# A first layer reordered with two probability buffers, second-layer values in other banks, heads 8 to 15 centred on GpSimd

### What is the reference?

```python
# layer 0 (4 key/value heads, each used by 4 query heads; rope = rotary embedding)
q, k, v = rope(rms(x) @ Wq), rope(rms(ctx) @ Wk), rms(ctx) @ Wv
p = softmax(q @ k.T / 8 + mask)
x = x + (p @ v) @ Wo
x = x + (silu(rms(x) @ Wgate) * (rms(x) @ Wup)) @ Wdown
# layer 1 (relative positions and segments; 16 key/value heads)
q, k, v, r = x @ Wq, ctx @ Wk, ctx @ Wv, position_encoding @ Wr
s = (q + cb) @ k.T + rel_shift((q + pb) @ r.T) + segment_term(q + sb)
p = softmax(s / 8 - 1e30 * mask)
y = layernorm((p @ v) @ Wo + x)
x = layernorm(relu(y @ W1 + b1) @ W2 + b2 + y)
```

### What does the change do?

- First layer: the queries of batch t + 2 are rotated in step t, a step earlier than before. TensorE begins a step with the transposes of queries and keys of batch t + 1 and both halves of their scores; the projections of t + 2, the down product, the transposes of probabilities of t, the gate and up products, the values, the second layer's queries (batch t - 2, before t - 3) and the output product follow. ScalarE and VectorE are ordered to match.
- Probabilities of the first layer alternate between `P` and a new `P_odd`, and its values between three buffers (before two).
- First-layer transposed probabilities go to banks 6, 7, 0, 1, values to 6 and 7, the second layer's queries to 0 and 1. Second-layer values go to banks 3 and 4 (before 6 and 7), and the second half of its scores is issued right behind the first half of the values.
- In both layers GpSimd adds the negated maximum to heads 8 to 15 (`centre`), and ScalarE takes one exponential of these eight heads together; heads 0 to 7 are as before.
- The scratch space for dynamic DMA is set to 1024.

Core of the diff; in the three `step0` (TensorE, ScalarE, VectorE, in this order) only kept and new lines are shown, the old order stands in the listing above.

```diff
-Q1_BANKS = {B - 3: (0, 1), B - 2: (6, 7), B - 1: (4, 3)}
+Q1_BANKS = {B - 2: (6, 7), B - 1: (4, 3)}
+PT_BANKS = (6, 7, 0, 1)
...
+AV_BANKS = (3, 4)
...
-VA0 = two("VA0", [C, GKV, D])
+VA0 = [sb(f"VA0{n}", [C, GKV, D]) for n in range(3)]
...
+P0 = [P, sb("P_odd", [128, NH, C])]
...
     def transpose_q(f, k):
         pe.wait_ge(a["q_roped"], f + 1)
-        at_least(pe, a["pt_out"], 4 * f)
+        at_least(pe, a["at_out"], 2 * (f - 1))
...
         pe.wait_ge(a["qt_out"], 2 * (f + 1))
         if k == 0:
-            at_least(pe, a["at_out"], 2 * f)
+            at_least(pe, a["pt_out"], 4 * (f - 1))
+            reach("key_out", g["key_out"], issued["key"])
+            reach("q_out", e["q_out"], issued["q"])
         for i in range(4):
...
-                pe.wait_ge(a["q_out"], 2 * upto_last(m + 2))
+                pe.wait_ge(a["s_masked"], 2 * upto_last(m + 2))
+            if n == 2 and s is a:
+                pe.wait_ge(a["q_out"], 2 * upto_last(m + 3))
+            banks, probs = (PT_BANKS, P0[m % 2]) if s is a else (S_BANKS, P)
             for slot in range(4 * n, 4 * n + 4):
-                mm = nc.tensor.transpose(ps[0:C, S_BANKS[n], (slot % 4) * S:(slot % 4 + 1) * S], P[:, slot, :], ident[:, :])
+                mm = nc.tensor.transpose(ps[0:C, banks[n], (slot % 4) * S:(slot % 4 + 1) * S], probs[:, slot, :], ident[:, :])
             mm.then_inc(s["pt_ready"], 1)
...
-            mm = nc.tensor.matmul(ps[half(u), k, :], VA0[p][:, 2 * k + u, :], PT[:, 8 * k + u:8 * k + 8:2, :],
+            mm = nc.tensor.matmul(ps[half(u), 6 + k, :], VA0[m % 3][:, 2 * k + u, :], PT[:, 8 * k + u:8 * k + 8:2, :],
...
-        banks = Q1_BANKS.get(b, (4, 5))
+        banks = Q1_BANKS.get(b, (0, 1))
         if banks == (0, 1):
+            pe.wait_ge(a["pt_out"], 4 * upto_last(step + 1))
+            reach("q_out", e["q_out"], issued["q"])
+            issued["q"] = 2 * (b + 1)
+        elif banks == (6, 7):
             pe.wait_ge(a["at_out"], 2 * B)
-        elif banks == (6, 7):
-            pe.wait_ge(a["pt_out"], 4 * B)
...
-        elif k == 0:
-            pe.wait_ge(e["pt_out"], 4 * (f - 1) + 2)
         else:
-            pe.wait_ge(e["at_out"], 2 * f)
+            pe.wait_ge(e["pt_out"], 4 * (f - 1) + 2 + 2 * k)
...
     def weigh_values1(m, p, k):
         pe.wait_ge(e["v_out"], 2 * (m + 1))
-        pe.wait_ge(e["pt_out"], 4 * m + 3 + k)
+        pe.wait_ge(e["pt_out"], 4 * m + 2 + 2 * k)
+        if k == 0:
+            at_least(pe, e["ht_out"], m - 1)
+            pe.wait_ge(a["x1t_out"], B)
+        else:
+            at_least(pe, e["y_ready"], m)
+        pieces_out()
         for i in range(4):
             for u in range(2):
-                mm = nc.tensor.matmul(ps[half(u), 6 + k, i * S:(i + 1) * S], VA1[p][:, 2 * (4 * k + i) + u, :],
+                mm = nc.tensor.matmul(ps[half(u), AV_BANKS[k], i * S:(i + 1) * S], VA1[p][:, 2 * (4 * k + i) + u, :],
...
+        pe.wait_ge(e["at_out"], 2 * (upto_last(m + 2) - 1) + 1)
...
     def step0(t):
         p = t % 2
         tiles = BD_STEPS.get(t, ()) if t < LAG else ()
...
         if t == -1:
             project_relative((0, 1, 2))
         if active(t + 1):
             transpose_q(t + 1, 0)
             transpose_q(t + 1, 1)
             transpose_k(t + 1)
...
+            scores0(t + 1, 0)
+            scores0(t + 1, 1)
+        if active(t + 2):
+            project(t + 2, p)
+            project_kv(t + 2)
+        if active(t - 2) and t < LAG:
             down0(t - 2, p)
...
         if active(t - 1):
             transpose_normed0(t - 1)
...
+        if active(t):
+            transpose_probs(t, a, range(4))
+        if tiles:
+            pe.wait_ge(a["kt_out"], t + 2)
+            reach("x1t_out", a["x1t_out"], t - 1)
+            reach("hnt_out", a["hnt_out"], t)
+        for n in tiles:
+            positions(n, t, BD_BANKS[n % 2], 2)
         if active(t - 1):
             pieces_out()
             gate_and_up(t - 1)
...
+        if active(t):
+            weigh_values0(t, p, 0)
+            weigh_values0(t, p, 1)
+        if t in KEY_STEPS and t < LAG:
+            project_keys(KEY_STEPS[t], (0, 1), (0, 1))
+        if active(t - 2) and t < LAG:
+            project_q1(t - 2, t)
         if t == 0:
             pieces_out()
             position_biases((0,), 3)
         if active(t):
             project_out0(t)
+        if t in KEY_STEPS and t < LAG:
+            project_keys(KEY_STEPS[t], (2, 3), (0, 1))
         if t == -1:
             project_relative((3,))
             pe.wait_ge(a["kv_out"], t + 3)
...
         if t == 0:
             pieces_out()
             position_biases((1,), 3)
+        if t in (1, 2):
+            pieces_out()
+            reach("xp_ready", a["xp_ready"], t + 1)
+            reach("ht_ready", a["ht_ready"], t)
+            position_biases((t + 1,), 4)
...
         if active(s):
             weigh_values1(s, p, 0)
+        if active(s + 1):
+            scores1(s + 1, 1)
+        if active(s):
+            weigh_values1(s, p, 1)
+        if tiles:
+            pe.wait_ge(e["at_out"], 2 * (s + 1))
         for n in tiles[2:3]:
             positions(n, s + LAG, (4, 3))
-        if active(s):
-            weigh_values1(s, p, 1)
         if active(s - 1) and s < B:
             transpose_normed1(s - 1)
         for n in tiles[3:4]:
             positions(n, s + LAG, (4, 3))
         if active(s + 1):
             values(s + 1, 0)
-        for n in tiles[4:5]:
-            positions(n, s + LAG, (4, 3))
-        if active(s + 1):
-            scores1(s + 1, 1)
-        for n in tiles[5:6]:
+        for n in tiles[4:6]:
             positions(n, s + LAG, (4, 3))
         if active(s + 1):
             rows_and_segments(s + 1)
...
     def exps(f, k, s):
-        act.wait_ge(s["s_max"], 2 * f + k + 1)
-        MX = MX0 if s is a else MX1
-        for n in range(8 * k, 8 * k + 8):
-            last = nc.scalar.activation(P[:, n, :], P[:, n, :], ACT.Exp, bias=MX[:, n:n + 1])
-        last.then_inc(s["p_ready"], 1)
+        probs = P0[f % 2] if s is a else P
+        if k == 1:
+            act.wait_ge(s["s_centred"], f + 1)
+            nc.scalar.activation(probs[:, 8:16, :], probs[:, 8:16, :], ACT.Exp).then_inc(s["p_ready"], 1)
+        else:
+            act.wait_ge(s["s_max"], 2 * f + 1)
+            MX = MX0 if s is a else MX1
+            for n in range(8):
+                last = nc.scalar.activation(probs[:, n, :], probs[:, n, :], ACT.Exp, bias=MX[:, n:n + 1])
+            last.then_inc(s["p_ready"], 1)
...
-        at_least(act, a["pv_ready"], 2 * (f - 1))
+        at_least(act, a["pv_ready"], 2 * (f - 2))
         nc.scalar.activation(KS[:, :], ps[0:C, 2, 0:GKV * D], ACT.Copy, scale=rstd[p][0:C, 1:2])
-        nc.scalar.activation(VA0[p][:, :, :], ps[0:C, 2, GKV * D:].rearrange("c (g d) -> c g d", g=GKV),
+        nc.scalar.activation(VA0[f % 3][:, :, :], ps[0:C, 2, GKV * D:].rearrange("c (g d) -> c g d", g=GKV),
...
     def step0(t):
         p = t % 2
         tiles = BD_STEPS.get(t, ()) if t < LAG else ()
...
+        if t == -1:
+            relative_positions((1,))
         if active(t + 1):
             evict_qt(t + 1, 0)
             evict_qt(t + 1, 1)
             evict_k(t + 1)
...
         if t == 0:
+            relative_positions((2,))
             nc.scalar.activation(DW[:, :], ps[:, 2, 256:256 + NH], ACT.Copy, scale=SCALE).then_inc(g["dw_out"], 1)
...
         if active(t - 1):
             normed(t - 1, 1 - p)
         if active(t + 3) and t > FIRST_STEP + 1:
             split_high(t + 3, 1 - p)
...
+        if active(t + 1):
             exps(t + 1, 0, a)
...
         if active(t + 2):
             evict_q(t + 2, p, 0)
             evict_q(t + 2, p, 1)
...
+        if t == -1:
+            position_products((0, 1))
+        if t == FIRST_STEP + 1:
+            split_high(t + 3, 1 - p)
+        if active(t - 2) and t < LAG:
+            evict_x1(t - 2)
+        if active(t - 1):
+            evict_normed(t - 1)
+        if active(t):
+            evict_probs(t, a, (0, 1))
+        if active(t + 2):
+            evict_kv(t + 2, p)
+        if active(t):
+            evict_probs(t, a, (2, 3))
+        for n in tiles:
+            evict_positions(n, BD_BANKS[n % 2])
         if t == 0:
...
+            position_products((2, 3))
         if active(t - 1):
             tanh(t - 1)
...
+        if active(t):
+            evict_attn(t, a)
+        if t in KEY_STEPS and t < LAG:
+            evict_keys(KEY_STEPS[t], (0, 1), (0, 1))
+        if active(t + 1):
+            exps(t + 1, 1, a)
+        if t in KEY_STEPS and t < LAG:
+            evict_keys(KEY_STEPS[t], (0, 1), (2, 3))
         if t == 0:
...
+            evict_position_biases((0, 1), 3)
+        if t in (1, 2):
+            evict_position_biases((t + 1,), 4)
...
-            evict_attn(s, e, (0,))
+            evict_attn(s, e, (0, 1))
...
-        if active(s + 1) and tiles:
+        if active(s + 1):
             exps(s + 1, 1, e)
```

(125 more changed lines are left out.)

43 lines of the change are left out of this document (4 added, 39 removed).

### What does the profiler show before the change?

How to read it: one execution, slowest core, us unless ns; L and a number is a source line. 1 busy time by engine, 2 the same in 40 slices (tenths; PEclk the granted TensorE clock), 3 DMA queues, 4 the chain that set the end, 5 groups by cost and what they waited for, 6 DMA issues and landing times.

```text
span 347.2 us, 6056 instructions; the slowest of 8 cores (344.3 to 347.2 us)
## 1 busy us (share of the span) xinstructions
PE 295.6 (85%) x2048; PEld 256.9 (74%) x2048; DVE 242.0 (70%) x440; ACT 213.4 (61%) x594; POOL 131.0 (38%) x115
## 2 busy tenths in 40 slices
PE   0886988989898989859788997999998989898873
PEld 0675766858596969559685997888898879797863
DVE  3797397686888888876614878573765784868654
ACT  3488797887858585921624135654778577674841
POOL 0627044271818182830006306051242644445031
PEclk9987698999999999969899898999999999999998
DMA  7996010101026100000635300222450303000000
GB/s 160 279 309 153 0 32 2 32 0 32 3 84 166 46 1 9 0 8 28 268 133 185 100 3 0 102 102 116 192 202 2 107 3 110 0 9 9 3 8 25
DMA packets 14934, 26.23 MB, mean 76 GB/s; under 512 B 5507, under 2 KB 10680, under 8 KB 14776
## 3 DMA queue, kind: packets, MB, share of 16 engines
q1 hardware_dynamic: 14904, 25.84, 23.3%
HBM read 16.54 MB, written 9.29 MB: 74 GB/s over the span
## 4 chain that ended last, share of the span: by engine, by line
PE 57%; DVE 18%; ACT 14%; issue 7%; DMA 1%; SPq 1%; POOL 1%; DVEq 0%; POOLq 0%; ACTq 0%
PE ps L545 9%; ACT P L821 8%; PE ps L513 6%; PE ps L422 5%; PE ps L465 5%; PE ps L568 4%; PE ps L496 4%; PE ps L433 4%; DVE RS L1071 3%; PE ps L355 3%; DVE P L1075 2%; PE ps L476 2%; PE ps L85 2%; DVE QB L1083 2%; DVE T L1095 2%
## 5 line engine op out<-in xcount | busy, mean ns | idle before, releaser
L821 ACT ACTIVATE P<-P,MX 128x77 f32<-128x77 f32 x256 | 67.5, 355 | 0.7 <-DVE MX L1201 0.7
L433 PE MATMUL ps<-ident,P 128*77 128x128 f32 x256 | 35.9, 286 | 15.4 <-DVE P L1075 15.2
L773 ACT COPY PT<-ps 77x512 f32<-77x512 f32 x64 | 34.0, 587 | 18.4 <-PE ps L433 18.4
L433 PEld LDWEIGHTS ps<-ident,P 128*77 128x77 f32 x256 | 29.3, 152 | 19.4 <-DVE P L1075 18.8
L1438 POOL TENSOR_TENSOR T<-segf,DS 128x1232 f32<-128x1232 f32 x8 | 18.1, 2266 | 60.8 <-DVE QT L1211 60.8
L1071 DVE TENSOR_REDUCE RS<-P 128x8 f32<-128x616 f32 x32 | 25.3, 791 | 20.1 <-ACT P L821 20.0
L1075 DVE TENSOR_TENSOR P<-P,RS 128x616 f32<-128x616 f32 x32 | 30.7, 958 | 1.1
L782 ACT COPY AT<-ps 128x512 f32<-128x512 f32 x32 | 18.7, 588 | 19.5 <-PE ps L568 13.2
L1197 DVE TENSOR_TENSOR P<-ps,T 128x616 f32<-128x616 f32 x16 | 12.7, 796 | 23.8 <-PE ps L545 23.8
L1448 POOL TENSOR_TENSOR rs<-ve,halfneg 128x1 f32<-128x1 f32 x16 | 13.9, 881 | 33.4 <-DVE ve L1237 33.4
L1379 POOL TENSOR_TENSOR T<-QE,rope_q 128x1024 f32<-128x1024 f32 x7 | 19.2, 2742 | 11.2 <-ACT QE L830 11.2
(11 more groups left out here) (157 smaller groups left out, 758.1 us busy)
## 6 DMA issues: line engine op xcount, KB each, us to landing
bd_scratch<-ev SPq DMA_DIRECT2D x32, 216.0 KB, 2.6
BD<-bd_scratch SPq DMA_DIRECT2D x8, 848.5 KB, 5.7
w_scratch<-BD SPq DMA_DIRECT2D x1, 1648.0 KB, 7.3
wo<-in_wo_dram SPq DMA_DIRECT2D x2, 512.0 KB, 7.5
WM<-w_scratch SPq DMA_DIRECT2D x1, 616.0 KB, 5.6
P<-in_wq_dram SPq DMA_DIRECT2D x2, 256.0 KB, 4.8
XT<-in_xT_dram SPq DMA_DIRECT2D x8, 64.0 KB
XC<-in_x_dram SPq DMA_DIRECT2D x8, 64.0 KB
```

The lines of the kernel that those rows point to most:

```text
L433: mm = nc.tensor.transpose(ps[0:C, S_BANKS[n], (slot % 4) * S:(slot % 4 + 1) * S], P[:, slot, :], ident[:, :])
L773: nc.scalar.copy(PT[:, 4 * n:4 * n + 4, :], ps[0:C, S_BANKS[n], :].rearrange("c (n q) -> c n q", n=4)).then_inc(s["pt_out"], 1)
L821: last = nc.scalar.activation(P[:, n, :], P[:, n, :], ACT.Exp, bias=MX[:, n:n + 1])
```

### How fast was the old version?

| what | before |
|---|---|
| median of 3 runs | 349.18 us (348.61 to 349.95) |
| the profiled execution's own time | 349.07 us |
| span of its slowest core (core 4) | 347.2 us (all cores 344.3 to 347.2) |
| TensorE matmuls busy | 295.6 us, 85% of the span |
| VectorE busy | 242.0 us, 70% |
| ScalarE busy | 213.4 us, 61% |
| GpSimd busy | 131.0 us, 38% |
| mean granted TensorE clock, core 4 | 0.946 of full speed |
| chain that ended last | TensorE 57%, VectorE 18%, ScalarE 14% |

### What did the forecast say?

Bound by TensorE and the handoffs around it; about 3 us each off steady first-layer steps, tile stretch and second layer, less 1 us for GpSimd's longer queue: 8 us off 349.2, so 341 us, range 332 to 351.

### Faster or slower?

The edit cost 17.2% of the run time.

| what | before | after |
|---|---|---|
| median, 4 runs each | 348.89 us | 409.31 us (408.17 to 409.64) |
| ratio, 95% interval | | 1.172 (1.169 to 1.176) |
| profiled span of the slowest core | 347.2 us | 407.5 us |
| TensorE matmuls busy | 295.6 us | 317.6 us |
| first product of second-layer scores begins at | 202.5 us | 245.7 us |

The change made the kernel 60 us slower: 43 us in the first layer, 17 us in the second. TensorE ran the same 2048 matmuls. Its idle time rose from 51.6 to 89.9 us, and its busy time by 22 us.

What follows compares the result with a forecast made beforehand.

Steps and rivals of the forecast that it cites:

- Both waits should shrink: TensorE's waits for normalised probabilities (15.2 us in 13) and for rotated queries (8.2 us in 7) should both get shorter.
- the steady first-layer steps gain 3 us: First layer: the steady steps lose about 3 us, since most of their idle time returns as the new wait.
- A wait of about 1 us per step before the scores: TensorE waits for one copy of queries and two smaller copies of keys before the scores, roughly 7 us in all.
- The second layer gains 3 us: The second layer gets about 3 us shorter, out of some 8 us idle.
- The additions on GpSimd: Each costs about 1.1 us; one exponential of 0.7 us replaces eight of 2.8, freeing ScalarE of 2.1 us per half.
- the rival named in the prediction: GpSimd's addition delays its own work and slows VectorE, about 0.7 us in sixteen steps: about 353 us; slower, chance 0.16.
- The tile stretch: First-layer stretch with the position tiles: about 3 us shorter, as its 4.3 us wait for rotated queries shortens.

### Why was the prediction wrong?

The prediction was 341 us, 332 to 351; measured were 409.3.

**The main cause.** The first layer's new order cost most: with the second layer put back as it was, the kernel still took 394.2 us against 348.9, 45 of the 60 us. The order closes a loop through the in-order queues. TensorE ends a step waiting for VectorE (the output product for its read of the second layer's queries; in two early steps also the products for the position biases, for its residual sum), and VectorE's first large operation of the next step waits for scores that TensorE can only make after that, with transposes and two sets of copies between. A step took 24.1 us instead of 17.7 with VectorE busy 15.3 and 15.1 us. The loop was opened at three places: the output product's wait removed, GpSimd's product of queries and cosines for the rotation moved forward (no gain of this one alone was seen), and the bias products moved to mid-step. Then the kernel took 391.9 us and the first layer was 18 us shorter, about two fifths of its 43 us.

Most of the other 26 us is not explained, but the traces show where it lies. 20 us are there by the end of the third step: 7.9 at the first residual sum (64.7 us, before 56.8), 6.6 in the step behind it (25.4, before 18.8) and 5.5 in the next two. The fourth to sixth steps together are within 1 us of the kernel before, and the last 5 us come between the last residual sum but one and the second layer's first scores.

Half of the 7.9 us can be seen to arise in the changed kernel's trace. Its ScalarE makes its part of a relative-position table (`relative_positions((1,))`), for which it waits for VectorE, ahead of the first copies of queries and keys; before, this came behind them. The copy of the queries and the first scores before, and the table and the first scores after:

```profile
17.43 1.07 ACT L796 COPY QT<-ps 128x512 f32<-128x512 f32 x2 [2.82 <-PE ps L412]
...
19.41 4.03 PE L422 MATMUL ps<-KT,QT 128*128 128x154 f32 x16 [0.76 <-ACT KT L790]
```

```profile
20.10 1.76 ACT L876 ACTIVATE RB<-ps,se_of,head_of 128x204 f32<-128x204 f32 x4 [4.93 <-DVE RB L1156]
21.73 1.08 ACT L804 COPY QT<-ps 128x512 f32<-128x512 f32 x2
...
23.44 3.95 PE L428 MATMUL ps<-KT,QT 128*128 128x154 f32 x16 [5.19 <-ACT KT L798]
```

The first scores start 4.0 us later. No run moved the table back, so how much of this reaches the end is not shown.

The second buffer of probabilities, the third of values and the new size of the scratch space for dynamic DMA were never run alone. The DMA work itself is the same: 14904 packets and 25.84 MB on the main queue, before and after.

**"Both waits should shrink", and the steady first-layer steps gain 3 us.** This is the step that failed: a steady step became 6.4 us longer (17.7 to 24.1) in place of shorter. The waits for probabilities and for rotated queries did shrink, from 15.2 to 10.4 us and from 8.2 to 4.0, but the prediction took a list of waits as if each were idle time to be had by itself. It never followed the new order around one step, to see what the last operation of each engine waits for. The largest new wait, 16.1 us of TensorE before four output products, came from one line that the diff does not touch: `pieces_out()` in `project_out0` (the output product) waits for the second layer's queries, which before were issued long ahead of it in the step. Now they are issued right before it, and into banks 0 and 1 while the output product writes bank 5, so the wait protects nothing.

**A wait of about 1 us per step before the scores, 7 us in all.** The single wait was sized right, the sum was not: seven waits came to 7.5 us, and an eighth, before the first scores, took 5.2. And the wait was added to TensorE's time alone, while VectorE stood still 3.2 us in the steady step until the scores were there.

**The second layer gains 3 us.** It lost 17: with its part of the change alone the kernel took 366.5 us against 349.3. TensorE's idle time there was taken as some 8 us, but 144.7 us less 127.9 busy leave 16.9. The prediction counted the banks that the values left and not those they entered, which the position pieces (products of queries and relative positions), the key products and the MLP use. The step with seven pieces took 31.3 us instead of 23.4, with its values and scores ahead of the last four pieces and no longer between them. Whether the banks or this order cost the time was not taken apart.

**The additions on GpSimd.** An addition took 1.22 us (1.1 forecast) and the exponential of 616 columns 0.71 us (0.7 forecast). But eight exponentials were priced at 8 times 355 ns, 2.8 us, and they overlap: the profile before has 67.5 us for 256 of them, 2.1 us for eight. So ScalarE is freed of 1.4 us per half and not 2.1, and its busy time fell from 213.4 to 189.6 us. That these additions lengthen GpSimd's queue and so make the kernel slower, the rival named in the prediction, was wrong as a cause: without the additions and with eight exponentials again it took 412.4 us, 3 us more.

**The clock.** The prediction held TensorE's time constant. Its busy time rose by 22 us with the same matmuls, as the mean granted clock of the slowest core fell from 0.946 to 0.897; the two levels are full and half speed (2.4 and 1.2 GHz). After an idle time of 4.0 us the 16 instructions of the output product took 3.76 us, at the lower level (granted clock 0.50); with the wait for the queries removed they took 1.95. The Trainium skill, TensorE: Matmul & The Clock Gate, "HAM oscillation — how this bites in real kernels", describes this: gaps in TensorE's work make the clock fall again and again, and the work behind each gap starts slow. The trace agrees: the mean clock of the steady step was 0.85 of full speed with the wait and 1.00 without.

**The tile stretch.** Forecast 3 us shorter; the step with the first position pieces went from 30.4 to 32.2 us. The 4.3 us wait for rotated queries ahead of it did go, but the step before grew from 21.9 to 25.0: there the output product waited 4.8 us for the read of the second layer's queries.

### What carries over to other kernels?

When a change reorders several in-order engines, walk once around a whole step: for the last operation of each queue ask what it waits for, and for the first of the next step what must have happened; a wait at both ends on the same pair of engines is a loop, and its length is the step. Look through shared helpers for waits that were harmless in the old order, and when banks are moved, count who uses the new ones in the fullest step. A removed wait can return at a later operation, as it did here at the bias products (3.5 us before, 8.1 after the removal), so judge it by the length of the step and not by the wait's own row. And price several small operations by the busy time of their group: their mean time times their number counts twice what overlaps.

### What did the runs show of the hardware?

GpSimd multiplies the queries by the cosines of the rotation while VectorE multiplies by the sines. Moving the cosine product ahead in GpSimd's queue did not shorten the step (20.7 and 20.5 us), as VectorE's wait for it turned into longer operations: its busy time in the step rose from 15.2 to 18.3 us. A product of two SBUF operands on VectorE took 0.69 us by itself and 2.85 us when it started 0.56 us after the 2.87 us product on GpSimd: it ended 0.5 us behind it. Reductions, with one operand, were not stretched: the sum over 616 columns took 0.76 to 0.80 us throughout. The Trainium skill, SBUF — State Buffer, "Who interferes with whom", states that a VectorE instruction with two SBUF inputs and a GpSimd instruction that reads SBUF exclude one another for a whole instruction, and that `tensor_reduce` never contends on this chip. The durations here agree.

The second layer's new order pays for the same thing. Its multiplication by the inverse sums (616 columns) beside GpSimd's segment product, in a like step of the kernel before and of the changed kernel:

```profile
297.87 2.27 POOL L1438 TENSOR_TENSOR T<-segf,DS 128x1232 f32<-128x1232 f32 x1 [7.32 <-DVE QT L1211]
...
299.94 0.86 DVE L1075 TENSOR_TENSOR P<-P,RS 128x616 f32<-128x616 f32 x1
```

```profile
356.92 2.27 POOL L1433 TENSOR_TENSOR T<-segf,DS 128x1232 f32<-128x1232 f32 x1 [2.94 <-DVE QT L1206]
...
357.82 2.03 DVE L1070 TENSOR_TENSOR P<-P,RS 128x616 f32<-128x616 f32 x1
```

It started 2.1 us behind the segment product before and 0.9 us behind it after, and took 0.86 and 2.03 us. This comes with the second layer's order and banks, and neither with the addition on GpSimd nor with the single exponential: with the order and banks alone, and eight exponentials, it took 2.03 us too, in six of the second layer's sixteen multiplications where the kernel before has one.
